# Moving the transposes of the next tile into the last four steps of a tile

### What does this kernel compute?

```python
e = jnp.stack([tbl_0[ids[:, 0]], ..., tbl_38[ids[:, 38]]], axis=1)   # [2048, 39, 16]

def _cin(inputs, weights):
    X0 = inputs
    Xi = inputs
    res = []
    for W in weights:                                # W0 [39*39, 128], W1 [39*128, 128]
        mi = Xi.shape[1]
        z = jnp.einsum('bmd,bnd->bdmn', X0, Xi)
        z = z.reshape(z.shape[0], z.shape[1], M0 * mi)
        Xi = jnp.einsum('bdp,po->bod', z, W)
        res.append(Xi)
    return jnp.sum(jnp.concatenate(res, axis=1), axis=-1)

z = _cin(e, [W0, W1])
h = jnp.concatenate([z, dense_ctx], axis=1)
h = jnp.maximum(h @ W_top1 + b_top1, 0.0)
h = jnp.maximum(h @ W_top2 + b_top2, 0.0)
y = h @ W_top3
```

### Which lines change?

The constants become plain: with 780 pairs there are 6 fills to a quarter (`FILLS`) and 24 steps to a tile. Before, the split stood at step 14 and the four turns ahead of fills 16, 18, 20 and 22. After, the split stands at step 18 and the turns ahead of fills 20, 21, 22 and 23. The order of entries in the ring of banks is worked out anew to match. No operation is added, removed or resized.

```diff
-FIRST_TURN = STEP - 2 * TX
-LAY_OUT = FIRST_TURN - 2
+LAY_OUT = STEP - FILLS
...
             t, n = divmod(s, STEP)
-            k, odd = divmod(n - FIRST_TURN, 2)
-            return (t + 1, k) if k >= 0 and not odd and t + 1 < TILES else None
+            k = n - (STEP - TX)
+            return (t + 1, k) if k >= 0 and t + 1 < TILES else None
 
         def entry_of_fill(s):
 
             t, n = divmod(s, STEP)
-            turned = TX * (t + 1) + (max(0, (n - FIRST_TURN) // 2 + 1) if t + 1 < TILES else 0)
+            turned = TX * (t + 1) + (max(0, n - (STEP - TX) + 1) if t + 1 < TILES else 0)
             return s + turned
 
         def entry_of_turn(t, k):
-            return k if t == 0 else entry_of_fill(STEP * (t - 1) + FIRST_TURN + 2 * k) - 1
+            return k if t == 0 else entry_of_fill(STEP * t - TX + k) - 1
```

### What does the profiler show before the change?

How to read it: one execution, slowest core, us unless ns; L and a number is a source line. 1 busy time by engine, 2 the same in 40 slices (tenths; PEclk the granted TensorE clock), 3 DMA queues, 4 the chain that set the end, 5 groups by cost and what they waited for, 6 DMA issues and landing times.

```text
span 850.2 us, 13645 instructions
## 1 busy us (share of the span) xinstructions
PE 801.4 (94%) x4960; PEld 706.5 (83%) x4960; DVE 560.9 (66%) x946; ACT 533.9 (63%) x1033; POOL 523.3 (62%) x550
## 2 busy tenths in 40 slices
PE   4737798999999999999999999999999999999997
PEld 3526587889898989899898989899898989898887
DVE  4986685576766666676757666675767666666641
ACT  3765675575757576675757576665757575765640
POOL 6777777777777777777777777777576670000000
PEclk9976999999999999999999999999999999999999
DMA  6403112121121212121121212121211211010000
GB/s 158 140 7 84 53 23 69 23 69 24 23 56 26 65 23 70 23 69 23 29 58 25 58 23 70 23 69 24 67 22 25 55 25 60 16 62 17 17 1 1
DMA packets 64073, 37.66 MB, mean 44 GB/s; under 512 B 48681, under 2 KB 60235, under 8 KB 63958
## 3 DMA queue, kind: packets, MB, share of 16 engines
q1 hardware_dynamic: 46598, 32.30, 13.6%
q0 software_dynamic: 17408, 4.49, 6.7%
HBM read 21.00 MB, written 15.74 MB: 43 GB/s over the span
## 4 chain that ended last, share of the span: by engine, by line
PE 83%; POOL 12%; issue 4%; ACT 0%; DVE 0%; DMA 0%; POOLq 0%
PE mps L364 16%; POOL emb L269 11%; PE zps L323 10%; PE x1ps L335 10%; PE x1ps L336 10%; PE x1ps L337 9%; PE gps L355 4%; PE gps L357 4%; PE gps L356 4%; PE mps L384 3%; PE x1ps L342 3%; PE zps L314 3%; PE mps L373 2%; PE mps L374 2%; PE x1ps L332 2%
## 5 line engine op out<-in xcount | busy, mean ns | idle before, releaser
L269 POOL DMA_INDIRECT emb<-tbl_dram,ids_all x544 | 522.6, 961 | 179.2 <-issue 164.6
L454 ACT ACTIVATE zh<-zps 128x512 fp32r<-128x512 f32 x384 | 228.5, 595 | 145.1 <-PE zps L323 144.1
L601 DVE TENSOR_TENSOR zl<-zps,zh 128x512 fp32r<-128x512 f32 x384 | 263.2, 685 | 58.7 <-ACT zps L455 58.2
L455 ACT ACTIVATE zps<-zps 128x512 f32<-128x512 f32 x384 | 228.3, 595 | 0.0
L620 DVE COPY gt<-gps 128x320 f32<-128x320 f32 x256 | 124.9, 488 | 137.4 <-PE gps L357 136.4
L323 PE MATMUL zps<-x2t,sel 80*128 80x512 f32 x384 | 172.0, 449 | 2.2 <-DVE x2t L595 1.1
L364 PE MATMUL mps<-gt,w_sb 128*128 128x128 f32 x1248 | 161.2, 275 | 0.6 <-DVE gt L620 0.6
L364 PEld LDWEIGHTS mps<-gt,w_sb 128*128 128x128 f32 x1248 | 156.6, 191 | 4.8 <-DVE gt L620 0.8
L335 PE MATMUL x1ps<-zh,w0h 128*128 128x512 f32 x384 | 153.5, 400 | 0.0
L336 PE MATMUL x1ps<-zh,w0l 128*128 128x512 f32 x384 | 152.9, 398 | 0.0
L337 PE MATMUL x1ps<-zl,w0h 128*128 128x512 f32 x384 | 151.2, 394 | 0.0
(11 more groups left out here) (74 smaller groups left out, 760.2 us busy)
## 6 DMA issues: line engine op xcount, KB each, us to landing
xrows<-x SPq DMA_DIRECT2D x16, 960.0 KB
xdiag<-xrows SPq DMA_DIRECT2D x256, 40.0 KB
emb<-tbl_dram,ids_all POOLq DMA_INDIRECT x544
wt<-w_top_dram SPq DMA_DIRECT2D x2, 512.0 KB
gt<-w_first_dram SPq DMA_DIRECT2D x1, 384.0 KB, 5.1
gt<-dense_t_dram SPq DMA_DIRECT2D x3, 128.0 KB
gt<-w_second_dram SPq DMA_DIRECT2D x1, 320.0 KB
gt<-tbl_dram SPq DMA_DIRECT2D x5, 62.5 KB
```

The lines of the kernel that those rows point to most:

```text
L269: pool.indirect_dma_start(emb[u][:, f, :], None, tables[f], bass.IndirectOffsetOnAxis(ap=ids_all[:, t, f:f + 1], axis=0)).then_inc(emb_in[ ...
L454: act.activation(zh[:, s % ZRING, :], src, ACT.Square).then_inc(zh_made, 1)
L455: act.activation(src, src, ACT.Square).then_inc(zf_made, 1)
L601: dve.tensor_tensor(zl[:, s % ZRING, :], src, zh[:, s % ZRING, :], ALU.subtract).then_inc(zl_made, 1)
```

### How long did it take before?

| | |
|---|---|
| time, 3 runs | 852.04 us (851.27 to 852.37) |
| profiled execution | 852.04 us, span 850.2 us |
| TensorE matmul busy | 801.4 us, 94% |
| VectorE / ScalarE busy | 560.9 us, 66% / 533.9 us, 63% |
| GpSimd busy | 523.3 us, 62%; last gather starts at 702.0 us |
| chain that ended last | PE 83%, POOL 12%, issue 4% |
| TensorE busy from 106 to 128 us | 21.68 of 22 us, granted clock 1.00 |
| TensorE busy from 128 to 149 us | 18.48 of 21 us, granted clock 0.92 |
| TensorE busy from 300 to 500 us | 200.00 of 200 us, granted clock 1.00 |
| splits of x, high part (ScalarE) | 16, from 57.6 to 750.5 us |
| copy of a turn, low part of a fill (VectorE) | 0.68 us, 0.69 us |

### What did the forecast say?

The prediction took GpSimd's gathers to bound the start up to tile 2's split, and TensorE the rest. From 852.0 it took 8.8 and 0.5 and added 2.5, giving 845.2; it predicted 845.0 us, range 841.5 to 851.5.

### Did it help?

New time over old: 1.013, so slower.

The change made the kernel slower: 862.35 us (861.85 to 863.33, 4 runs) against 851.65 us before (849.82 to 852.37, 4 runs), a ratio of 1.013 with a 95% interval of 1.0117 to 1.0142. The profiled execution of the changed kernel took 863.61 us, its span is 861.8 us, 11.6 us more than before.

The account below looks back on a forecast made before the run.

Parts of the forecast that it names:

- The step that failed: VectorE's copies and subtractions in four successive slots, 8.3 us against some 10 of TensorE: 0.15 to 0.2 us wait, 14 tiles, 2.5 us.
- The way to slower that was named: VectorE and ScalarE late to the first turn and the copy before the next tile's first fill: 0.8 us per tile, 854 us.
- The gain at the start: TensorE does the work of slots 16 to 19 inside tile 2's 9.3 us wait: 8.8 us come off the end.
- what tile 1 saves lost again at tile 2: At the start, the part saved at tile 1 is lost again in waiting for tile 2's gather.
- 0.5 us to the clock: A shorter TensorE wait may return up to 1 us of the clock, 0.92 in that stretch; 0.5 us entered the sum.
- TensorE sets the end in the steady part: From 149 us to the tail TensorE has no gap, so savings come from the start and new waits cost full length.
- No gather beyond tile 2's came to bind: Tile 3's rows should land near 179 us, the split is due near 184, so no later gather binds.

### Why was the prediction wrong?

The forecast was 845.0 us, faster, and the kernel came out slower at 862.35 us, against 851.65 us before.

**The main cause.** Each tile lost 1.1 us on TensorE (48.39 us against 47.29), 1.0 of them in one wait: fill 22 (of 0 to 23) waits for VectorE to copy the second turn out of its PSUM bank, and this copy stands in VectorE's queue behind a copy of g, a result of the second layer, that waits for products which TensorE issues later. VectorE idles 1.36 us meanwhile, and TensorE has no other work between those products and the next turn. With nothing but the turns' copies moved to the head of their steps the kernel took 846.64 us and a tile 47.34 us. The same move on the kernel before the change left it at 852.08 us. In a tile in the middle the turn's copy was ready before 489 us, did not pass the copy of g that waited until 490.20 us, and started at 490.61. These rows agree with what the Trainium skill says in "PSUM — Partial Sum Buffer", section "Engine vs sequencer instructions": "ScalarE/VectorE/GpSimdE queues are strict FIFO".

**The step that failed.** The prediction allowed 0.15 to 0.2 us of wait a tile, 2.5 us in all, from a sum of VectorE's work: 8.3 us in four slots that last 10 us on TensorE. The sum was fair (VectorE's busy time did not change, 560.9 and 560.8 us, and the rows of four slots in a middle tile add up to 8.3 us), but it asked whether VectorE has time enough and not whether a copy is done by its date. The term measured 14.3 us from tile 2 on. With the turns spread, a copy has two steps until the ring of three banks comes round to it, and packed it has one. An idle wait ahead of it fits in two steps, and in one only where TensorE has other work after the products for g: the third turn's copy stood behind an idle wait of 1.58 us and held up no fill, with products of the top network in between. With the turns packed four steps earlier, where no copy of g stands ahead of the second and third copy and second-layer products follow those for g ahead of the second turn, a tile took 0.11 us more than before the change.

**The way to slower that was named.** It was given 0.8 us a tile, 11 us in all, and 854 us, for VectorE and ScalarE coming late to the first turn and to the copy ahead of the next tile's first fill. Its direction was right and its size was under the 1.1 us measured, but its places were wrong: neither the first turn (the split ends 35.01 us after the tile's first fill and the first turn starts at 36.58 us) nor the last copy (it ends at 496.35 us, and that fill starts at 496.79) holds TensorE up. It had a chance of 0.08, too little for a term that had not been traced through the queue.

**The gain at the start.** The forecast was 8.8 us, from four slots done inside a 9.3 us wait ahead of tile 2's turns. That wait was misplaced: it is the wait for the very first tile's split (tile 0's), which ended at 66.5 us before the change, and it stays, 9.1 us after. The splits of tiles 1 and 2 were waited for 5.4 and 2.5 us. The changed kernel removed all but 1.5 us of these and yet came from its first fill to tile 2's only 4.1 us faster, since waits for turns' copies were at work in the first two tiles as well: five between 85 and 170 us, 3.7 us in all by the rows. With the copy first, the same stretch was 8.8 us shorter than before (81.15 us against 89.94), 6.4 us of it from the two waits. The other 2.4 us go with a granted clock of 1.00 between 128 and 149 us, where it had been 0.92: before the change TensorE idled 2.5 us for tile 2's split, and between 140 and 144 us it was granted 0.58, so partly 1.2 GHz and not 2.4. The missing 0.08 of 21 us are 1.7 us, an estimate; the rest stays open. That the 8.8 us come out alike is luck: the reasoning had one wait of 9.3 us and what tile 1 saves lost again at tile 2, and neither was so. The forecast also gave 0.5 us to the clock. Over 85 to 106, 106 to 128 and 128 to 149 us the granted clock was 0.92, 1.00 and 0.92 before the change and 1.00, 0.92 and 1.00 after it: low in one stretch and not in two, which by the same estimate is some 1.7 us.

**What held.** TensorE sets the end in the steady part, so a new wait counts in full on each tile (13 tiles of 1.10 us are 14.3 us). No gather beyond tile 2's came to bind: after tile 1 TensorE waits for no split. And a later split saves time at the start: with the turns still spread, and split and turns one step later, the kernel took 848.26 us against 852.03.

### What carries over to other kernels?

When a change shortens the distance between a buffer's producer and its next user, sum the work of the engine that frees it, and then also walk its queue in program order: what stands ahead of the freeing copy, on which result of the waiting engine it depends, and whether the waiting engine has other work in between. Put the copy that gives back a scarce buffer at the head of its step, ahead of copies whose inputs come later. Before a long wait in a total is given a place, ask for the waits by stretch of time.

### What was not expected of the hardware?

In the trace of the changed kernel with the turn's copy first, the granted clock fell in the tail, where TensorE waits for each layer in turn. It idled 1.59 us up to 823.16 us, and from 826 to 830 us the clock was 0.50, the level of 1.2 GHz; over 820 to 830 us it was 0.72. In the five other traces it stayed at 1.00 in those 10 us, though with the turns spread and one step later TensorE was busy for the same 7.68 of them. From the last tile's first fill to the end this execution took 77.5 us, and 74.6 to 74.7 us passed before the change, after it, and with the turns one step later: about 3 us. The runs of the kernel with the copy first spread over 4.6 us (843.92 to 848.47), and those of the changed kernel over 1.5 us. Three of its six runs took 843.92 to 845.27 us at a mean granted clock of 0.984 to 0.986, and three 848.00 to 848.47 us at 0.978 to 0.980, so the spread goes with the clock. That it is this fall in the tail is shown for the one traced execution alone.
